# Merging a lane's first segment with its carried sum in the first graph layer only

### What does this kernel compute?

```python
def gat_conv(x, W, attn_l, attn_r, src, dst, n_nodes):
    H, D = attn_l.shape
    feat = (x @ W).reshape(n_nodes, H, D)
    el = jnp.einsum('nhd,hd->nh', feat, attn_l)
    er = jnp.einsum('nhd,hd->nh', feat, attn_r)
    e = jax.nn.leaky_relu(el[src] + er[dst], NEG_SLOPE)
    m = jax.ops.segment_max(e, dst, num_segments=n_nodes)
    ex = jnp.exp(e - m[dst])
    denom = jax.ops.segment_sum(ex, dst, num_segments=n_nodes)
    alpha = ex / denom[dst]
    out = jax.ops.segment_sum(alpha[:, :, None] * feat[src], dst, num_segments=n_nodes)
    return out.reshape(n_nodes, H * D)
x = gat_conv(h, W1, attn_l1, attn_r1, src, dst, n)   # 8 heads of 64
x = jax.nn.elu(x)
out = gat_conv(x, W2, attn_l2, attn_r2, src, dst, n) # 1 head of 256
```

### What was edited?

In the layer-one edge pass alone a subclass of Tails is used. After a period's tail is known, GpSimd gathers, for each lane, the last running row of the lane's first segment (or an end slot), VectorE and ScalarE join it with the carried sum, and the joined row is stored behind the period's running rows, in a place of its own; a node whose first lane is followed by others is then found in one row. The index pass works out those places (array slot, a fourth index row), and the hidden pass gathers a single row a node and only divides by its denominator. Layer two keeps two rows.

```diff
-    def sync_none(self, sp):
+    def tail_free(self, dve, q):
+        dve.wait_ge(self.out, 16 * (2 * q + 2))
...
+class MergedTails(Tails):
...
+    def tail_free(self, dve, q):
+        wait(dve, self.out, 16 * q)
+
+    def scalar_carry(self, act, q):
+        act.wait_ge(self.fixed, 16 * (q + 1))
+        super().scalar_carry(act, q)
...
+        at = n % PB * G + j
+        if at == G + 9:
+            self.vector_top(dve, q)
+        if at in (G + 12, G + 13, G + 14):
+            self.vector_merge(dve, q, at - G - 12)
...
+    def sync(self, sp, n):
+        if n % PB == 0 and n:
+            self.sync_fix(sp, n // PB - 1)
+        if n % PB == 1 and n >= PB:
+            self.sync_out(sp, n // PB - 1)
...
+    def sync_fix(self, sp, q):
+        sp.wait_ge(self.ready, q + 1)
+        sp.dma_start(self.tl[P - 1:P, :], self.cb[P - 1:P, :]).then_inc(self.fixed, 16)
+
+    def gather(self, pool, q):
+        pool.wait_ge(self.stored[0], 16 * PB * (q + 1))
+        pool.wait_ge(self.stored[1], 16 * PB * (q + 1))
+        wait(pool, self.merged, q)
+        self.nc.gpsimd.indirect_dma_start(out=self.head[:, :], out_offset=None, in_=self.sums[0:q * RP + CAP, :],
+                                          in_offset=bass.IndirectOffsetOnAxis(ap=self.k.slot[:, q:q + 1], axis=0)
+                                          ).then_inc(self.slot_in, 16)
+
+    def pool(self, pool, n, j):
+        if n % PB == 2 and n >= PB and j == 4:
+            self.gather(pool, n // PB - 1)
...
+        nc.vector.tensor_tensor(self.gm[:, :], self.tl[:, L.max:L.row], self.head[:, L.max:L.row], ALU.max).then_inc(self.top_step, 1)
...
+        self.nc.scalar.activation(self.ss[:, :, :], self.dd[:, :, :], ACT.Exp).then_inc(self.merge_exp, 1)
...
+            v = row[:, 0:W].rearrange("p (h e) -> p h e", h=H)
+            c(nc.vector.tensor_tensor(v, v, broad(self.ss[:, part, :], L.dim), ALU.mult))
+            c(nc.vector.tensor_tensor(row[:, W:W + H], row[:, W:W + H], self.ss[:, part, :], ALU.mult))
+        else:
+            c.done()
+            nc.vector.tensor_copy(self.tl[:, L.max:L.row], self.gm[:, :])
+            nc.vector.tensor_tensor(self.tl[:, 0:W + H], self.tl[:, 0:W + H], self.head[:, 0:W + H], ALU.add).then_inc(self.merged, 1)
+
+    def sync_out(self, sp, q):
+        sp.wait_ge(self.merged, q + 1)
+        sp.dma_start(self.sums[q * RP + CAP:(q + 1) * RP, :], self.tl[:, :]).then_inc(self.out, 16)
...
 hidden_pass, gpsimd:
-                for i, (at, src) in enumerate([(1, a["sums1"]), (2, k.tails1)]):
-                    nc.gpsimd.indirect_dma_start(out=rows[:, b, i, :], out_offset=None, in_=src,
-                                                 in_offset=bass.IndirectOffsetOnAxis(ap=k.index[:, at, n:n + 1], axis=0)
-                                                 ).then_inc(rows_in[b], 16)
+                nc.gpsimd.indirect_dma_start(out=rows[:, b, :], out_offset=None, in_=k.sums1,
+                                             in_offset=bass.IndirectOffsetOnAxis(ap=k.index[:, 1, n:n + 1], axis=0)
+                                             ).then_inc(rows_in[b], 16)
...
 hidden_pass, shares(g):
-                c1(nc.vector.tensor_tensor(m[:, :, :], at[:, :, 0, L.max:L.row], at[:, :, 1, L.max:L.row], ALU.max))
+                c1(nc.vector.reciprocal(rec[:, gb, :, :], rows[:, rb * KB:(rb + 1) * KB, L.den:L.max]))
                 c1.done()
-                wait(dve, sc_ready, g)
...
+                c1(nc.vector.tensor_tensor(rec[:, gb, :, :], rec[:, gb, :, :], broad(k.has[:, g * KB:(g + 1) * KB], 8), ALU.mult))
                 c1.done()
...
 hidden_pass, vector, each block:
-                for j in range(2):
-                    v = at[:, j, 0:512].rearrange("p (h e) -> p h e", h=8)
-                    last = nc.vector.tensor_tensor(v, v, broad(q[:, g % 2, i, j, :], L.dim), ALU.mult)
-                last.then_inc(step2, 1)
-                dve.wait_ge(step2, n + 1)
                 wait(dve, ex_ready, n - 1)
-                nc.vector.tensor_tensor(agg[:, b, :], at[:, 0, 0:512], at[:, 1, 0:512], ALU.add).then_inc(agg_ready, 1)
+                by_head = "p (h e) -> p h e"
+                nc.vector.tensor_tensor(agg[:, b, :].rearrange(by_head, h=8), rows[:, n % HB, 0:512].rearrange(by_head, h=8),
+                                        broad(rec[:, g % 2, i, :], L.dim), ALU.mult).then_inc(agg_ready, 1)
...
 hidden_pass, scalar:
-                if i == 2 and g < Q - 1:
-                    exponents(g + 1)
```

More of the change, by code:

```diff
@@ L27 @@
 GN = KB * BK
+RP = CAP + P
 TR = P + 1
@@ L434, in index_pass @@
         mk = s.sb("mk", [P, 2, Q, Q])
-        red = s.sb("red", [P, 4, Q])
+        red = s.sb("red", [P, 5, Q])
         pos = s.sb("pos", [P, Q])
@@ L448, in index_pass @@
         turn = s.sb("turn", [P, Q, Q])
-        vals = s.sb("vals", [P, 4, Q])
+        vals = s.sb("vals", [P, 5, Q])
         par = s.sb("par", [P, 3, Q], I32)
@@ L464, in index_pass @@
         lack = s.sb("lack", [NB, BK])
-        w = s.sb("w", [NB, 4, BK])
-        place = s.sb("place", [NB, 4, BK])
+        w = s.sb("w", [NB, 6, BK])
+        place = s.sb("place", [NB, 5, BK])
         took = s.sb("took", [P, 4, Q, J], I32)
@@ L480, in index_pass @@
         row8 = s.sb("row8", [8, Q, P])
+        last_lane = s.sb("last_lane", [P, P])
+        ends = s.sb("ends", [P, 2, Q])
         p_s = s.ps("p_s", [P, 512])
@@ L627, in _ @@
             c(V.tensor_copy(vals[:, 3, :], own_len[:, :]))
+            c(V.tensor_tensor(vals[:, 4, :], own_len[:, :], small, ALU.mult))
             c.done()
-            for i in range(4):
+            for i in range(5):
                 c(V.tensor_tensor(mk[:, i % 2, :, :], turn[:, :, :], across(vals[:, i, :]), ALU.mult))
@@ L687, in _ @@
             c(V.scalar_tensor_tensor(place[:, 0, :], lack[:, :], NONE, xp[:, 0:BK], ALU.mult, ALU.add))
[L688 to L691, removed]
+            c(V.tensor_tensor(place[:, 2, :], xp[:, BK:2 * BK], has[:, :], ALU.mult))
+            c(V.tensor_copy(place[:, 4, :], has[:, :]))
+            for i in (1, 4):
+                c(V.tensor_tensor(w[:, i, :], lane[:, 1, :], lane[:, 0, :], ALU.is_gt))
+                c(V.tensor_tensor(w[:, i + 1, :], lane[:, 1, :], z3[:, 2, :], ALU.is_gt))
+            c(V.scalar_tensor_tensor(w[:, 3, :], q2[:, 1, :], float(P), xp[:, BK:2 * BK], ALU.mult, ALU.add))
+            c(V.scalar_tensor_tensor(z3[:, 0, :], q2[:, 1, :], float(RP), lane[:, 1, :], ALU.mult, ALU.add))
             c(V.scalar_tensor_tensor(lane[:, 0, :], q2[:, 1, :], float(TR), lane[:, 0, :], ALU.mult, ALU.add))
@@ L752, in _ @@
                             ALU.mult).then_inc(own_ready, 1)
+            at_q = at[:, :].unsqueeze(1).to_broadcast([P, Q, J])
+            line = "p q j -> p (q j)"
+            c(V.tensor_copy(other[:, :, :].rearrange(line)[:, 0:T - 1], k.same[:, 1:T]))
+            c(V.memset(other[:, Q - 1, J - 1:J], 0.0))
+            c(V.tensor_scalar(last_lane[:, :], k.iota[:, :], float(P - 1), None, ALU.is_equal))
+            c.done()
+            c(V.tensor_tensor(part[:, 0, :, :], other[:, :, :], at_q, ALU.mult))
+            c.done()
+            c(V.tensor_tensor(part[:, 1, :, :], at_q, part[:, 0, :, :], ALU.subtract))
+            c.done()
+            c(V.tensor_tensor_scan(mine[:, :, :].rearrange(line)[:, ::-1], other[:, :, :].rearrange(line)[:, ::-1],
+                                   part[:, 1, :, :].rearrange(line)[:, ::-1], 0.0, ALU.mult, ALU.add))
+            c(V.tensor_tensor(part[:, 0, :, :], at_q, broad(red[:, 4, :], J), ALU.is_equal))
+            c.done()
+            c(V.tensor_copy(ends[:, 0, :], mine[:, :, 0]))
+            c(V.tensor_tensor(part[:, 0, :, :], part[:, 0, :, :], mine[:, :, :], ALU.mult))
+            c.done()
+            V.tensor_reduce(ends[:, 1, :], part[:, 0, :, :], AX.X, ALU.add).then_inc(ends_ready, 1)
             dve.wait_ge(shifted, 1)
@@ L776, in _ @@
             c(V.tensor_scalar(k.break_[:, :, :], k.break_[:, :, :], -1.0, BIG, ALU.add, ALU.mult))
+            dve.wait_ge(slots_spread, 1)
+            c(V.scalar_tensor_tensor(k.slot[:, :], k.iota[:, 0:Q], float(RP), p_s[:, 0:Q], ALU.mult, ALU.add))
             c.done()
@@ L793, in _ @@
             last.then_inc(own_spread, 1)
+            pe.wait_ge(ends_ready, 1)
+            nc.tensor.matmul(p_s[:, 0:Q], shift[:, :], ends[:, 0, :], start=True, stop=False)
+            nc.tensor.matmul(p_s[:, 0:Q], last_lane[:, :], ends[:, 1, :], start=False, stop=True).then_inc(slots_spread, 1)
 class Mixing:
@@ L858, in sync_last @@
     def sync_last(self, sp):
+        self.tails.sync_fix(sp, Q - 1)
         self.tails.sync_out(sp, Q - 1)
@@ L1064, in pool_last @@
     def pool_last(self, pool):
-        pass
+        self.tails.gather(pool, Q - 1)
     def vector_last(self, dve):
@@ L1071, in vector_last @@
         self.tails.vector_join(dve, Q - 1)
+        self.tails.vector_top(dve, Q - 1)
+        for part in range(3):
+            self.tails.vector_merge(dve, Q - 1, part)
```

(109 more changed lines are left out.)

40 lines of the change are left out of this document (23 added, 17 removed).

### Where does the old version spend its time?

One profiled execution on the slowest core, in us unless ns is written; L12 is line 12 of the kernel. 1 busy time (PEld: TensorE's weight loads), 2 busy tenths in 40 slices (PEclk: granted clock), 3 DMA queues, 4 the chain that ended last, 5 costly groups with the idle time before them and its releaser, 6 DMA issues. The chain is left out here.

```text
span 3600.3 us, 33860 instructions
## 1 busy us (share of the span) xinstructions
PE 2150.5 (60%) x7289; PEld 1354.6 (38%) x7289; DVE 2346.6 (65%) x5584; ACT 1911.7 (53%) x6229; POOL 2178.0 (60%) x2067
## 2 busy tenths in 40 slices
PE   6700555554554444443664004788888878878999
PEld 5600333332332333332443002444554445544565
DVE  6872788887888888786775244555565545655732
ACT  3301888787877767675443223544554445544632
POOL 2337677666777767673775766666666666666300
PEclk9855667666656655555887556899989989989999
DMA  6414899998999999996554475555555555555410
GB/s 219 125 21 121 324 359 351 338 334 329 353 351 375 361 327 371 333 373 247 152 142 99 142 234 166 161 170 183 188 159 170 178 165 184 171 159 181 151 36 12
DMA packets 249058, 793.62 MB, mean 220 GB/s; under 512 B 72064, under 2 KB 120035, under 8 KB 222197
## 3 DMA queue, kind: packets, MB, share of 16 engines
q0 software_dynamic: 132448, 379.32, 33.9%
q1 hardware_dynamic: 86327, 391.15, 28.6%
q10 hardware_dynamic: 30078, 20.99, 2.3%
HBM read 414.03 MB, written 378.16 MB: 220 GB/s over the span
## 5 line engine op out<-in xcount | busy, mean ns | idle before, releaser
L1349 POOL DMA_INDIRECT e_rows<-scratch_table,k_src x1664 | 1745.1, 1049 | 837.4 <-issue 397.8
L1458 DVE SCALAR_TENSOR_TENSOR e_ring<-e_ring,k_same,e_rows 128x520 f32<-128x520 f32 (+1 forms) x1560 | 968.0, 621 | 458.5 <-ACT e_rows L1481 177.0
L1481 ACT ACTIVATE e_rows<-e_rows 128x64 f32<-128x64 f32 (+1 forms) x4160 | 1199.8, 373 | 35.0 <-issue 29.9
L2116 PE MATMUL e_p_y<-e_wfo,e_h 128*121 128x256 f32 x1664 | 414.4, 404 | 135.3 <-DVE e_y L1878 117.4
L2116 PEld LDWEIGHTS e_p_y<-e_wfo,e_h 128*121 128x121 f32 x1664 | 323.4, 197 | 242.0 <-issue 124.2
L2090 PE MATMUL e_p_a<-e_xt,e_wf 128*128 128x484 f32 x832 | 383.9, 607 | 22.5 <-ACT e_xt L2040 11.7
L2025 ACT ACTIVATE e_h<-e_p_a,e_shift,e_scale 128x484 f32<-128x484 f32 x208 | 151.7, 750 | 448.1 <-remote 295.0
L1878 DVE SCALAR_TENSOR_TENSOR e_y<-e_p_y,e_w,e_y 121x256 f32<-121x256 f32 x416 | 181.3, 478 | 304.2 <-remote 105.9
L2102 PE MATMUL e_p_b<-e_h,e_wf 128*128 128x484 f32 x832 | 360.0, 572 | 7.9 <-issue 7.4
L1427 DVE TENSOR_TENSOR e_rows<-e_rows,e_shared 128x4096 f32<-128x4096 f32 x52 | 229.7, 4418 | 18.7 <-ACT e_shared L1471 7.5
L971 PE MATMUL e_p_kv<-e_wkv,nd_feat 128*121 128x512 f32 x208 | 184.6, 1039 | 92.0 <-DVE nd_feat L876 62.8
(11 more groups left out here) (405 smaller groups left out, 3589.8 us busy)
## 6 DMA issues: line engine op xcount, KB each, us to landing
scratch_sums<-e_ring SPq DMA_DIRECT2D x104, 2112.0 KB
scratch_sums<-e_ring SPq DMA_DIRECT2D x104, 1032.0 KB
e_rows<-scratch_table,k_src POOLq DMA_INDIRECT x1664
scratch_table<-na_frow ACTq DMA_DIRECT2D x52, 245.8 KB
scratch_table<-hi_frow ACTq DMA_DIRECT2D x52, 124.8 KB
na_x<-in_x SPq DMA_DIRECT2D x13, 484.0 KB
e_wkv<-in_x SPq DMA_DIRECT2D x52, 121.0 KB
scratch_res<-e_wkv SPq DMA_DIRECT2D x52, 121.0 KB
```

Of the source, the lines that this page charges most:

```text
L1349: nc.gpsimd.indirect_dma_start(out=rows[:, n % B, g, :], out_offset=None, in_=table, in_offset=bass.IndirectOffsetOnAxis(ap=k.src[:, n * G ...
L1458: nc.vector.scalar_tensor_tensor(ring[:, i, j - c0, 0:W + H], prev, k.same[:, n * G + j:n * G + j + 1], rows[:, rb, j, 0:W + H], ALU.mult, ...
L1481: last = nc.scalar.activation(rows[:, rb, j, at], rows[:, rb, j, at], ACT.Copy, scale=rows[:, rb, j, W + h:W + h + 1])
L2116: last = nc.tensor.matmul(self.p_y[bank][0:BK, i * D:(i + 1) * D], self.h2[:, e % 2, kt, v:v + BK], self.wfo[:, e, kt, :], start=kt == 0, ...
```

### How long did it take before?

| what | value |
|---|---|
| time, median of 3 runs (lowest to highest) | 3574.6 us (3569.72 to 3576.8) |
| the profiled execution: its time, its span | 3602.09 us, 3600.3 us |
| busy share of the span: VectorE (DVE), GpSimd (POOL), TensorE (PE), ScalarE (ACT) | 65%, 60%, 60%, 53% |
| first gathers of the layer-one edge pass, last sum kept | 310.33 us, 1678.49 us |
| hidden pass: first gather on GpSimd, last scatter | 1691.00 us, 1939.51 us |
| first gather of the layer-two edge pass's rows | 1953.98 us |
| one hidden block, DVE, at 1722.80 to 1724.01 us and before: scaling of two rows, their sum, ELU join, minimum | 1.28, 0.69, 0.68, 0.60 us |
| one hidden block, ACT, at 1890 to 1895 us: two functions, copy, two copies out, issue of a store, gap before the next | 0.63, 0.61, 0.54, 0.38, 0.17, 0.29, 0.35 us |
| one hidden block, PE, at 1724 us: four transposes, the product | 0.63, 2.00 us |

### Did it help?

Change in run time: -1.5%.

| | before | after |
|---|---|---|
| median (lowest to highest) | 3575.7 us (3569.72 to 3580.09) | 3521.2 us (3513.73 to 3528.57) |
| ratio of the times, 95% interval | | 0.985 (0.982 to 0.988) |
| the profiled execution's span | 3600.3 us | 3526.7 us |

A forecast was written before the change was run, and what follows sets the result against it. The prediction took GpSimd to pace the hidden pass before, and ScalarE in its loop with TensorE after. It summed 3574.6 - 62 + 25 + 6 + 4 = 3548 us, 8 times in 10 between 3522 and 3573 us.

The forecast's parts named there:

- ScalarE in its loop with TensorE becomes the limit, at 3.0 to 3.2 us a block: Hidden pass after the change: ScalarE's operations with gaps sum to 3.0 us, so 52 blocks make 161 us.
- the 62 us saved in the hidden pass: Hidden pass: the last sum starts near 1865 instead of 1930 us, which saves 62 us with a little lost.
- the 2.7 forecast: Hidden pass: with one gather GpSimd needs 2.7 us a block.
- GpSimd's gathers held the pass before: Hidden pass before: GpSimd sets the pace; two gathers and one scatter make 4.0 to 4.3 us a block.
- Without a pause: Hidden pass before: GpSimd issues 104 gathers and 52 scatters from 1691 to 1903 us, only 0.30 us between two.
- VectorE's 3.9 us a block: Hidden pass: VectorE's work falls from about 3.9 to about 2.2 us a block; GpSimd, not VectorE, sets the pace before.
- priced at 25 us: Layer-one edge pass: 3 us more VectorE work in each of 13 periods, two thirds of 39 us exposed.
- 6 us forecast: End behind the last period: a gather, the exponential and the join come first and cost 6 us.
- 4 us forecast: Index pass: the added operations cost 4 us, all from those ahead of the turning.
- The operations ahead of the turning: Index pass: the added operations that come before the turning cost 4 us.
- Those behind it cost nothing: Index pass: operations behind the turning are free, since GpSimd scatters until 299 us while VectorE ends at 254.
- The sum of the costs: Merging's costs together: 25 us in the edge pass, 6 at its end and 4 in the index pass.

### Why was the prediction wrong?

The direction was right and the size was not. The main cause of the measured outcome is the hidden pass: with it changed alone the kernel took 3491.2 us, 80 us (70 to 89) below the kernel before, and the merging took 26 to 36 us of that back. In the pass two things count together, the gather that is gone and the lighter join: alone they are worth 29 and 8 us, both 78.

- The step that failed: "ScalarE in its loop with TensorE becomes the limit, at 3.0 to 3.2 us a block", and with it the 62 us saved in the hidden pass. The size of the round was wrong: the pass ran at 2.79 us a block, and from its first gather to the next stage's it fell from 260.5 to 175.8 us, by 85. Of the 23 us missing from the forecast, 51 blocks times 0.3 us make 16. The term was mis-sized because ScalarE's recorded durations were added up (2.97 us); from start to start a round without a wait takes 2.32 us, and even with TensorE in the loop the last 20 blocks took 10.5 us for every four, 2.62 each. The Trainium skill, page "ScalarE: Activation LUTs", section "What ACT_TABLE_LOAD costs", says that back-to-back ACTIVATEs overlap by about 93 ns; the trace agrees, with a function of 0.63 us whose successor starts 0.54 us after it.
- Which engine limits the pass after the change: ScalarE in its loop with TensorE, as forecast, and GpSimd nearly level with it. From 1728.4 to 1843.3 us GpSimd issues 39 gathers and 39 scatters with, but for one pause of 1.2 us, 0.30 us between, 2.99 us a block. That is slower than the loop and than the 2.7 forecast, since the DMAs there take 1.04 to 1.54 us to issue and not 1.03. But GpSimd starts with 13 gathers ahead, and in this trace VectorE never waited for one: its work on a group of four blocks began 6.2 us or more after the group's last gather was issued. In two other runs with one gather a block the lead ran out and VectorE did wait: 4.5 us in all with the hidden pass changed alone, 6.3 us with the merging's vector work tripled.
- Right in the main: GpSimd's gathers held the pass before. A second, unused gather put into the changed pass brought the kernel from 3521.2 to 3597.3 us and the pass from 175.8 to 246.4, with VectorE busy 40% of the time and GpSimd, its gaps of 0.30 us included, 98% of 120 us. "Without a pause" was read too strictly: by 1903 us the kernel before had issued its 104 gathers but 40 of the 52 scatters, and from 1729 us on a block took 4.5 us and not 4.0 to 4.3, with five pauses of 0.9 to 2.7 us, four of them until ScalarE had copied out a small row. There VectorE waited for a gather only once (3.3 us), while ScalarE waited 41.5 us in 14 places, by the code for earlier row stores to land; with one gather and the old join it did not wait so at all. So part of the second gather's price may come from its transfers and not from GpSimd's issuing; the runs do not part the two.
- Only half told: VectorE's 3.9 us a block were a second limit just under the first. With one gather and the old join the pass took 225.2 us, so dropping a gather was worth 29 us (254.2 us with two gathers, the old join and the merging) and the lighter join 49 us more; the lighter join without the dropped gather was worth 8. The gain needs both.
- The layer-one edge pass was priced at 25 us, by taking two thirds of VectorE's 39 us of added work as exposed. Taking VectorE's two scalings and its sum out of the merging, 31 us of that work, left the kernel at 3525.0 us, the same; two thirds of it would be 21 us, which is outside the interval. In the traces blocks that hold the merging take longer and the others of the period less: over periods 1 to 12 the four blocks took 27.7, 23.0, 25.0 and 26.9 us before and 30.5, 24.6, 23.5 and 24.5 us after, 102.6 and 103.1 us in sum, worked out from the starts of each block's first sum. Tripling the same work did cost 46 us, so the slack lasts for about the work that the change adds. What the added gather, its waits and its stores cost in the edge pass was not measured by a run of its own.
- The end behind the last period: 6 us forecast, 6.2 found, but for another reason. The join is just off the path: without VectorE's scalings and sum the end took as long (18.7 us), with three times that work 22.3 us. GpSimd takes up the next stage only 11.6 us after its gather, in both kernels, and the gather, which by the code waits for the period's stores, is issued 7.1 us after the last sum is copied.
- The index pass: 4 us forecast, 9.2 found in the first pair of traces and 7.4 to 10.8 in the others that have the new index. The operations ahead of the turning cost what was forecast: from the first product of the pass to GpSimd's first scatter it took 60.6 us instead of 56.9. "Those behind it cost nothing" was wrong: GpSimd's 52 scatters took 75.2 us instead of 72.0, because three more of them run beside VectorE's operations on 128x832 elements and are issued more slowly. These two make 6.9 us; most of the rest of the 9.2 lies ahead of the pass's first product.
- The sum of the costs, 35 us forecast, is near the 26 to 36 measured, in part by luck: too much in the edge pass offset too little in the index pass. With 85 in place of 62 the same sum gives 3525 us, 4 from the measured 3521.2.

What stays open: index pass and end make some 14 us (7.5 and 6.2 in the run with the merging alone) of the merging's 26 to 36; the other 12 to 22 would lie in the edge pass. Its length in single traces ranges from 1348 to 1368 us without the merging and from 1365 to 1374 with the whole merging once, too wide to say which of the gather, the waits and the stores holds them.

### What carries over to other kernels?

Take an engine's round from start to start of the same instruction, not from the sum of recorded durations; they overlap, and a limit that is not yet reached is then set too high. Where a pass is paced by one engine, list the round of each of the others, since the gain ends at the next one; a change that lightens two engines at once can be worth far more than the two alone (29 and 8 us here, 78 together). An engine that starts some blocks ahead can even have the longer round and be waited for by nobody until its lead is used up. Work that is moved into a pass with waits in it is taken in only as far as the waits reach: 2.4 us of vector work a period vanished, 4.5 more did not.

### What did the runs show of the hardware?

- An indirect DMA of 121 rows mostly holds GpSimd for 1.01 to 1.06 us, in the hidden pass up to 1.54 us, and 0.30 us of gap, whatever the rows: 2,112-byte rows gathered and 4-byte values scattered alike. The gather of 128 rows at the end of the edge pass took 0.94 us.
- The same scatter takes 1.69 to 1.82 us beside VectorE's two-input operations on 128x832 elements and 2.62 us beside a scan of that size. The Trainium skill, page "GPSIMD Engine Reference", section "8. Key points", says that GpSimd shares its SBUF interfaces with VectorE and meets contention from DVE instructions with two SBUF inputs; the trace agrees, at 1.7 times the issue time.
- Waits that go by the code with the landing of stores grew with the gathers beside them: ScalarE's copies of finished products, which by the code wait for a row stored two blocks earlier, waited 41.5 us in the kernel before, 41.3 with the unused gather and 14.9 with the merging alone, all with two gathers a block; with one gather it was 5.1 us in the changed kernel and none with the old join.
- TensorE's granted clock was 0.83 on average in the hidden pass before and 0.93 after, and stood at 1.00 (2.4 GHz) from 1728 to 1843 us, when the engine was busy 84% of the time (96.75 of 115 us); in the whole pass before it was 60% (142.46 of 239). With the second gather it was 0.82 again, with the old join 0.89. Product and transposes take 2.00 and 0.63 us at the upper level and up to 3.83 and 1.07 below it, so a pass that is fed faster also runs its matmuls faster. Over the 52 blocks the products and transposes took some 24 us more than at the upper level in the kernel before and 3 us more in the changed one, so by these rows the clock's part in the 85 us is 21 us at most, an estimate; no run measured it.
